# Own orders for the first and last pass of a two-block residual kernel, the modulator ahead of the gate in the prologue, and beta in the language table

### What does this kernel compute?

```python
# block 1 on x (128 sequences, 64 steps, 256 channels); D = 128 decays
ctx = causal_ema(x, tau_ctx)
wg = sigmoid(concat([x, ctx]) @ Wg.T + bg)
gated = x * wg
h1 = gelu(x @ Wn1.T + bn1)                        # 64 wide
mod = 0.5 + sigmoid(h1 @ Wn2.T + bn2)             # one per decay
traces = vmap(lambda tau, m: causal_ema(gated * m[..., None], tau))(tau_raws, mod)
temporal = einsum('dbtc,dc->btc', traces, softmax(blend, axis=0))
gate = sigmoid(temporal @ Wtemp.T + btemp)
soma = gelu(x @ Wsoma.T + bsoma)
out = (soma * gate) @ Wout.T
x = x + layernorm(out) * gamma + beta
# block 2: an adapter by language, one of 10 for each sequence
h = relu(x @ W1[lang] + b1[lang])
x2 = x + h @ W2[lang] + b2[lang]
x = x + layernorm(x2) * gamma2[lang] + beta2[lang]
```

### What does the change do?

The first and the last pass get functions of their own on each engine, with their own lists of fills, in place of the shared order with conditions. In the prologue the matmuls and activations of the modulator go ahead of the gate's, and the weights' preparation on ScalarE and GpSimd is put in another order. For the last tile SyncE reads the eight languages into registers once, and issues `w1`, then `w2`, then the store of the tile before, then `rows`. Beta is no longer added to x by GpSimd: it is added once to b2 and beta2 in the table of the ten languages, which goes to a table in device memory from which `rows` are loaded, and ScalarE adds it as a bias where it copies the turned y for the adapter.

```diff
+FIRST_ACT_FILLS = fills("""
+    grows:0-1 n1:0 n2:0-1 soma:0 carry:0-1 soma:1
+""")
+FIRST_DVE_FILLS = fills("""
+    lag0:0-1 modT:0 lag0:2-5 state0:0-3 lag0:6-8 lag1:0 state1:0-3 lag1:1-2 state2:0-3 lag1:3-8 carryT:0-2
+""")
+FIRST_HELD_FILLS = fills("""
+    wg:0-1
+""")
+LAST_ACT_FILLS = fills("""
+    grows:0-1 yT:0-1 w1:0 carry:0-1
+""")
+LAST_DVE_FILLS = fills("""
+    lag0:0-1 modT:0 lag0:2-8 state0:0-3 lag1:0-4 state1:0-3 state2:0-3 lag1:5-8 carryT:0-2
+""")
+LAST_HELD_FILLS = fills("""
+    temp:0-1 out:0-1 w2:0-1
+""")
...
-ACT_ORDER = ("hi0", "hi1", "soma", "hi2", "far1", "hi3", "far2", "hi4", "far3", "hi5", "hi6", "hi7", "hi8", "far4",
+ACT_ORDER = ("hi0", "hi1", "far1", "hi2", "soma", "hi3", "far2", "hi4", "far3", "hi5", "hi6", "hi7", "hi8", "far4",
              "far5", "far6", "far7", "b1")
...
+            def load_down_of(lang_q, q):
+                sp.dma_start(w1[:, q // 2, :, (q % 2) * H:(q % 2 + 1) * H],
+                             w1_d[bass.ds(lang_q, 1), :, :].rearrange("l (k c) a -> c (l k) a", k=EH)).then_inc(w1_loaded, 16)
+
+            def load_rows_of(lang_q, q):
+                half = slice((q % 2) * T, (q % 2 + 1) * T)
+                sp.dma_start(rows[half, q // 2, :, :].rearrange("t r c -> t (r c)"),
+                             table_d[bass.ds(lang_q, 1), :].to_broadcast([T, 3 * E])).then_inc(rows_loaded, 16)
+
+            def load_up_of(lang_q, q):
+                row_half = slice(q // PAIRS * H, (q // PAIRS + 1) * H)
+                sp.dma_start(w2[row_half, q % PAIRS, :], w2_d[bass.ds(lang_q, 1), :, :].rearrange("l a c -> (l a) c"))\
+                    .then_inc(w2_loaded, 16)
+
...
+            for k in range(EH):
+                sp.dma_start(betc[:, k:k + 1], beta_d.rearrange("(k c o) -> k c o", c=P, o=1)[k]).then_inc(const_loaded, 16)
+            sp.dma_start(table, rows_d.rearrange("l (r c) -> l r c", r=3)).then_inc(table_loaded, 16)
...
+                if s is FIRST:
+                    sp.wait_ge(table_ready, 1)
+                    sp.dma_start(table_d.rearrange("l (r c) -> l r c", r=3), table).then_inc(table_stored, 16)
+                    sp.wait_ge(table_stored, 16)
                 if s.heavy:
                     load_up(n)
+
+            def last_pass(s):
+                n = s.n
+                sp.wait_ge(y_ready, PAIRS * n)
+                sp.dma_start(xn[:], pair_rows(x_d, n)).then_inc(xn_loaded, 16)
+                languages = [language(n, q) for q in range(SEQ)]
+                sp.wait_ge(act_filled, s.act("w1") + 1)
+                for q in range(SEQ):
+                    load_down_of(languages[q], q)
+                sp.wait_ge(held_filled, s.held("w2", 1) + 1)
+                for q in range(SEQ):
+                    load_up_of(languages[q], q)
+                sp.wait_ge(out_ready, PAIRS * n)
+                sp.dma_start(pair_rows(out_d, n - 1), z[:]).then_inc(stored, 16)
+                for q in range(SEQ):
+                    load_rows_of(languages[q], q)
...
+            def first_pass(s):
+                lag_banks(s, 0, 0, 2)
+                pe.wait_ge(dve_const, dve_step("decays2"))
+                mod_turned(s)
+                lag_banks(s, 0, 2, 3)
+                front_soma(FILL, 0)
+                front_soma(FILL, 1)
+                g_rows(s, 0)
+                lag_banks(s, 0, 3, 5)
+                g_rows(s, 1)
+                lag_banks(s, 0, 5, 6)
+                front_n1(s)
+                states(s, 0)
+                front_mod(s)
+                biases_by_language()
+                lag_banks(s, 0, 6, 9)
+                lag_banks(s, 1, 0, 1)
+                front_gate(s, 0, 0)
+                states(s, 1)
+                front_soma(s, 0)
+                lag_banks(s, 1, 1, 3)
+                front_gate(s, 0, 1)
+                states(s, 2)
+                front_gate(s, 1, 0)
+                lag_banks(s, 1, 3, 8)
+                front_gate(s, 1, 1)
+                lag_banks(s, 1, 8, 9)
+                carried(s, 0)
+                carried(s, 1)
+                carried_T(s, 0)
+                carried_T(s, 1)
+                carried_T(s, 2)
+                front_soma(s, 1)
+
+            def last_pass(s):
+                lag_banks(s, 0, 0, 2)
+                mod_turned(s)
+                tail_temporal(s, 0)
+                lag_banks(s, 0, 2, 9)
+                g_rows(s, 0)
+                tail_temporal(s, 1)
+                states(s, 0)
+                g_rows(s, 1)
+                tail_out(s, 0)
+                tail_out(s, 1)
+                lag_banks(s, 1, 0, 5)
+                states(s, 1)
+                tail_yT(s, 0)
+                tail_yT(s, 1)
+                states(s, 2)
+                tail_w1(s)
+                lag_banks(s, 1, 5, 6)
+                tail_w2(s)
+                lag_banks(s, 1, 6, 9)
+                carried(s, 0)
+                carried_T(s, 0)
+                carried(s, 1)
+                carried_T(s, 1)
+                carried_T(s, 2)
+
...
+            pe.wait_ge(hidden_loaded, 16)
+            front_n1(FILL)
             pe.wait_ge(dve_const, DVE_SOFTMAX)
             for e in range(EH):
                 pe.transpose(vbank[3][:, e * P:(e + 1) * P], soma[1][:, e, 0:P], ident[:]).then_inc(pe_const, 1)
-            pe.wait_ge(hidden_loaded, 16)
-            front_n1(FILL)
-            first_gate(0)
             pe.wait_ge(mod_loaded, 16 * MOD_LOADS)
             front_mod(FILL)
+            first_gate(0)
             first_gate(1)
...
+                if s is SECOND and e == 0:
+                    act.wait_ge(const_loaded, 16 * CONST_LOADS)
                 act.wait_ge(act_filled, s.act("yT", e) + 1)
-                act.activation(yT[:, e, :], a_bank(s, "yT", e)[:], ACT.Copy).then_inc(act_taken, 1)
+                act.activation(yT[:, e, :], a_bank(s, "yT", e)[:], ACT.Identity, bias=betc[:, e:e + 1]).then_inc(act_taken, 1)
...
             def drain_turned(h):
                 act.wait_ge(act_filled, DRAIN.a0 + 2 * h + 1)
-                act.activation(yT[:, :, h * HALF:(h + 1) * HALF],
-                               abank[(DRAIN.phases[0] + 2 * h) % ACT_RING][:].rearrange("c (e t) -> c e t", e=EH), ACT.Copy)\
-                    .then_inc(act_taken, 1)
+                for e in range(EH):
+                    last = act.activation(yT[:, e, h * HALF:(h + 1) * HALF],
+                                          abank[(DRAIN.phases[0] + 2 * h) % ACT_RING][:, e * HALF:(e + 1) * HALF],
+                                          ACT.Identity, bias=betc[:, e:e + 1])
...
             lag_weight("hi1")
-            front_hidden(FILL)
+            front_mod(FILL)
+            mod_high(FILL)
+            front_gate(FILL, 0)
+            lag_weight("far1")
+            lag_weight("hi2")
             act.wait_ge(soma_loaded, 16)
             act.activation(ws[:, 0, :, :], ws_raw, ACT.Copy).then_inc(act_const, 1)
-            front_mod(FILL)
-            lag_weight("hi2")
-            mod_high(FILL)
-            front_gate(FILL, 0)
-            for name in ("far1", "hi3", "far2", "hi4"):
+            for name in ("hi3", "far2"):
...
-            def x_plus_beta(s):
-                m = s.n - 1
-                pool.wait_ge(xn_loaded, 16 * s.n)
-                pool.wait_ge(y_ready, PAIRS * m)
-                pool.tensor_tensor(xn[:], xn[:], bet0[:, None, :].to_broadcast([P, PAIRS, E]), ALU.add)\
-                    .then_inc(xbeta_ready, 1)
...
+            def first_pass(s):
+                add_lags(s, 0, 1, 4)
+                x_low(s)
+                add_lags(s, 0, 4, 7)
+                mod_low(s)
+                add_lags(s, 0, 7, 9)
+                add_lags(s, 1, 1, 9)
+
+            def last_pass(s):
+                add_lags(s, 0, 1, 9)
+                first_rstd(s, 0)
+                first_rstd(s, 1)
+                add_lags(s, 1, 1, 3)
+                y_sum(s, 0)
+                add_lags(s, 1, 3, 4)
+                y_sum(s, 1)
+                add_lags(s, 1, 4, 6)
+                second_rstd(s, 0)
+                add_lags(s, 1, 6, 9)
+                second_rstd(s, 1)
+
...
+            pool.wait_ge(const_loaded, 16 * CONST_LOADS)
+            pool.wait_ge(table_loaded, 16)
+            pool.tensor_tensor(table[:, ::2, :], table[:, ::2, :], bet0[0:NL, None, :].to_broadcast([NL, 2, E]), ALU.add)\
+                .then_inc(table_ready, 1)
+            first_pass(FIRST)
...
-                    dve.wait_ge(xbeta_ready, s.n)
+                    dve.wait_ge(xn_loaded, 16 * s.n)
...
+            def first_pass(s):
+                lag_products(s, 0, 0, 2)
+                decayed_rows(s)
+                lag_products(s, 0, 2, 3)
+                dve.wait_ge(pool_const, POOL_ALL)
+                languages()
+                lag_products(s, 0, 3, 6)
+                blended_states(s, 0, 0)
+                blended_states(s, 0, 1)
+                lag_products(s, 0, 6, 9)
+                lag_products(s, 1, 0, 1)
+                centred_output()
```

(149 more changed lines are left out.)

10 lines of the change are left out of this document (1 added, 9 removed).

### What did one profiled run look like?

One profiled execution on the slowest core, in us unless ns is written; L12 is line 12 of the kernel. 1 busy time (PEld: TensorE's weight loads), 2 busy tenths in 40 slices (PEclk: granted clock), 3 DMA queues, 4 the chain that ended last, 5 costly groups with the idle time before them and its releaser, 6 DMA issues.

```text
span 737.0 us, 16312 instructions
## 1 busy us (share of the span) xinstructions
PE 694.0 (94%) x5202; PEld 533.9 (72%) x5202; DVE 606.7 (82%) x1508; ACT 303.4 (41%) x578; POOL 566.2 (77%) x649
## 2 busy tenths in 40 slices
PE   6699999999999999999999999999999999998963
PEld 4477777778777777868777776877777677776742
DVE  5786797978979797897979789797978889798754
ACT  7433344354433525344443534434343443442121
POOL 3657778878787887878789787878979787886843
PEclk9899999999999999999999999999999999999886
DMA  4303124142432415243332514233241423324132
GB/s 129 86 3 115 58 58 144 48 142 70 121 109 66 137 51 151 61 127 101 84 118 55 158 55 136 88 96 106 59 158 54 134 86 101 105 55 140 48 116 71
DMA packets 79060, 70.04 MB, mean 95 GB/s; under 512 B 40307, under 2 KB 66686, under 8 KB 78974
## 3 DMA queue, kind: packets, MB, share of 16 engines
q1 hardware_dynamic: 78830, 68.86, 31.6%
q10 hardware_dynamic: 144, 0.13, 0.1%
HBM read 60.57 MB, written 8.39 MB: 94 GB/s over the span
## 4 chain that ended last, share of the span: by engine, by line
PE 36%; POOL 15%; DVE 13%; SPq 13%; issue 12%; DMA 7%; ACT 3%; DVEq 0%; POOLq 0%; ACTq 0%
POOL temporal L1082 10%; PE xbank L443 9%; PE vbank L443 9%; DMA xT<-in_xT 6%; SPq L350 6%; SPq L355 6%; PE vbank L644 5%; POOL xs L1050 4%; DVE prod L1205 3%; PE abank L596 2%; PE vbank L476 2%; DVE prod L1207 2%; DVE blended L1327 2%; ACT xs L887 2%; PE abank L589 2%
## 5 line engine op out<-in xcount | busy, mean ns | idle before, releaser
L1082 POOL TENSOR_TENSOR temporal<-temporal,prod 128x480 f32<-128x480 f32 (+14 forms) x480 | 351.0, 731 | 56.2 <-DVE prod L1207 16.9
L443 PE MATMUL vbank<-mods,lagw 128*128 128x512 f32 (+8 forms) x864 | 234.3, 385 | 2.2 <-DVE blended L1327 1.6
L443 PEld LDWEIGHTS vbank<-mods,lagw 128*128 128x128 f32 x864 | 148.1, 191 | 22.4 <-issue 8.5
L1205 DVE TENSOR_TENSOR prod<-vbank,g 128x480 f32<-128x480 f32 (+7 forms) x256 | 136.5, 533 | 19.8 <-PE vbank L476 19.1
L1327 DVE TENSOR_TENSOR blended<-vbank,bw 128x512 f32<-128x512 f32 x192 | 121.6, 683 | 27.5 <-PE vbank L644 27.5
L443 PE MATMUL xbank<-xs,wg 128*128 128x512 f32 x360 | 98.9, 410 | 0.0
L476 PE MATMUL vbank<-mod,lagw_far 128*128 128x32 f32 (+6 forms) x448 | 91.4, 285 | 0.0
L476 PEld LDWEIGHTS vbank<-mod,lagw_far 128*128 128x128 f32 x448 | 81.4, 191 | 4.7
L1105 POOL TENSOR_TENSOR rows<-y,rows 128x1024 f32<-128x1024 f32 x30 | 71.0, 2387 | 12.6 <-DVE y L1277 12.6
L443 PEld LDWEIGHTS xbank<-xs,wg 128*128 128x128 f32 x360 | 63.3, 189 | 16.5 <-issue 5.0
L1050 POOL TENSOR_TENSOR xs<-xT,xs 128x1024 fp32r<-128x1024 f32 x15 | 32.7, 2181 | 51.4 <-ACT xs L887 51.4
(11 more groups left out here) (137 smaller groups left out, 1096.2 us busy)
## 6 DMA issues: line engine op xcount, KB each, us to landing
rows<-in_rows SPq DMA_DIRECT2D x128, 192.0 KB, 3.2
w<-in_w SPq DMA_DIRECT2D x256, 64.0 KB, 2.6
xT<-in_xT SPq DMA_DIRECT2D x16, 512.0 KB, 3.9
xn<-in_x SPq DMA_DIRECT2D x16, 512.0 KB, 3.9
out_dram<-y SPq DMA_DIRECT2D x15, 512.0 KB, 3.1
blended<-in_wgT SPq DMA_DIRECT2D x1, 512.0 KB, 5.1
out_dram<-y SPq DMA_DIRECT2D x2, 256.0 KB, 2.2
blended<-in_wsT SPq DMA_DIRECT2D x1, 256.0 KB, 4.2
```

What stands on the lines that cost most here:

```text
L443: last = pe.matmul(out, w(a), x(b), start=start and i == 0, stop=stop and i == 2)
L1082: pool.tensor_tensor(to, to, frm, ALU.add).then_inc(lags_added, 1)
L1205: last = dve.tensor_tensor(to[:, :, NI * j:HT], bank[:, :, NI * j:HT], g[s.par][:, e, :, 0:HT - NI * j], ALU.mult)
```

### What were the times without the change?

| | before |
|---|---|
| time, median of 3 runs | 736.3 us (736.03 to 736.41) |
| profiled execution: time, span | 738.83 us, 737.0 us |
| TensorE busy | 694.0 us (94%) |
| VectorE busy | 606.7 us (82%) |
| GpSimd busy | 566.2 us (77%) |
| ScalarE busy | 303.4 us (41%) |
| mean granted clock of TensorE | 0.979 |
| chain of waits, by engine | TensorE 36%, GpSimd 15%, VectorE 13%, SyncE's queue 13%, issue 12%, DMA 7%, ScalarE 3% |
| TensorE busy, tenths in 40 slices | 6699999999999999999999999999999999998963 |
| granted clock, tenths in 40 slices | 9899999999999999999999999999999999999886 |

### What did the forecast say?

The prediction took TensorE to bound the middle of the kernel and counted gains only at the two ends: 5 + 7 = 12 us, from 736.3 to 724.3 us, with a range of 717 to 731 us.

### Did it help?

Change in run time: -1.5%.

| | before | after |
|---|---|---|
| time, median | 736.36 us (735.71 to 736.63, 6 runs) | 726.18 us (724.29 to 727.36, 6 runs) |
| ratio | | 0.9849, 95% interval 0.983 to 0.9869 |
| profiled execution: time, span | 738.83 us, 737.0 us | 726.88 us, 725.1 us |
| TensorE busy | 694.0 us (94%) | 691.3 us (95%) |
| GpSimd busy | 566.2 us (77%) | 532.5 us (73%) |

The account below looks back on a forecast made before the run.

Parts of the forecast that it names:

- 5, 7 and 0 us: Forecast gains: 5 us in prologue and first pass, 7 us in last pass and drain, nothing in the fourteen full passes.
- The middle: Fourteen full passes: bound by TensorE, so dropping GpSimd's beta addition of 2.36 us a pass was counted as nothing.
- The modulator ahead of the gate: Prologue: the modulator ahead of the gate lets the lag banks start about 2 us earlier.
- The wait of 4.53 us ahead of the first states: First pass: moving products around the languages and more lag banks ahead of the states recovers about 3 us of 4.53.
- The wait for the drain's weights: Drain: the second adapter matmul's 3.26 us wait for weights goes nearly whole, as they are loaded ahead of the store.
- The two waits on VectorE in the last pass: State wait of 2.44 us and 5.27 us before the drain: about 2 us each, from moving half the norm earlier.

### Why was the prediction right in its sum, and where its parts were off?

**The main cause.** The time fell by 11.1 us (ratio 0.9849; 10.2 us between the medians), and it fell at the two ends alone. In the traces the first pass ends 6.5 us earlier (the second pass begins at 58.74 in place of 65.27 us), the last pass and drain take 5.6 us less (68.8 in place of 74.4 us), and the fourteen passes between take 597.58 us in place of 597.32. The forecast was 5, 7 and 0 us, 724.3 us in all; 726.18 us was measured. With only the last pass put back the kernel stood at 0.9932 of before, with only the prologue and first pass put back at 0.9899: each end pays, and 0.9932 times 0.9899 is 0.983, close to the whole. That the sum came out so near is in part luck: the two ends miss by about 1.5 us, one to each side, and in the first a term that failed was made up by the clock, which the forecast had not priced.

**The middle was read rightly.** GpSimd lost 2.36 us a pass, 31.9 us in fourteen passes, and the passes did not get shorter. In none of eight traces, with beta added by GpSimd or without, do they differ from 597.3 us by more than 0.3. The chain of waits named GpSimd for 15% of the span, but TensorE was busy for 591.4 of the 597 us, and its one listed wait came to 0.42 us in the pass looked at. A share of the chain isn't a price.

**The modulator ahead of the gate, forecast at 2 us, is worth next to nothing by itself.** The lag banks did start 1.08 us earlier. With the new prologue alone the kernel took 0.9992 of the time before (0.9974 to 1.0011): the lag banks started at 17.86 us, but TensorE then waited 0.81 us for GpSimd's half of the soma weights and 2.41 us (1.89 before) for ScalarE's soma activation. Its second lag bank came 0.6 us later than before, and so did the states, behind a wait of 4.59 us. The step that failed is "TensorE starts earlier, so the pass ends earlier": what it waits for next was not asked. Whether the earlier start pays under the new order of the first pass, no run shows.

**The wait of 4.53 us ahead of the first states was forecast to give 3 us and gave more than that, through the clock.** It fell to 2.12 us. The forecast named both parts of that: TensorE, with more lag banks ahead of the states, reached them 0.6 us later, and VectorE had its products ready 1.8 us earlier. It no longer waits 1.42 us for the second lag bank, and its language arithmetic takes 1.9 us in place of 3.1. That VectorE's part weighs more fits the run with the language arithmetic alone put later, where the wait fell to 1.68 us with TensorE's old order. Behind the old wait TensorE ran at 0.51 of its clock for 6.6 us; behind the new one at 1.00. The pass's idle time on TensorE fell by 2.6 us (46.40 - 39.16 = 7.24 before, 40.90 - 36.24 = 4.66 after) and its busy time by 2.9 us, with the earlier start of 1.1 us that makes the 6.5, to 0.1 us. That the clock is a cost of its own was shown with the wait left in place and 16 matmuls that nobody reads put into it: the states started no earlier, the clock stayed at 1.00, and the second pass began 2.43 us earlier. The forecast saw low clocks in the profile and gave them no term; this made up for the prologue's 2 us that did not come.

**The wait for the drain's weights, forecast at 3.26 us, went whole, but not all of it came back as idle time.** SyncE's new order alone, with nothing else changed, removed it and gave 0.9916 (0.9893 to 0.9939), at least the wait's 0.9957. Before, the eight loads of `w2` went out behind the store and between those of `rows`, the last at 721.91 us; now they go out in one run of 5.7 us ahead of the store. In that run's trace the last pass and drain took 3.6 us less. TensorE's idle time fell by 1.7 us of that, as another wait, ahead of the drain, grew from 5.27 to 6.52 us; the rest is busy time at a higher clock (the last adapter matmuls took 1.08 us in place of 1.97). How much of the 6.2 us in the times is the clock's is not settled.

**The two waits on VectorE in the last pass, forecast at 2 us each, gave 1.9 and nothing.** The one ahead of the drain fell from 5.27 to 3.35 us, with the first half of the second norm ahead of the last products; it is 3.35 us in both traces with the new last pass, and 4.98 us or more in the six without, but no run moved the norm alone. The one ahead of the states (2.44 us) came back as 0.20, 0.94 and 1.30 us at the three groups of states: the products and blends that VectorE owes TensorE there were reordered, not taken away. The step that failed is that one reordering would shorten both waits. In the times the engines' new orders do not show beside SyncE's (0.9899 with both, 0.9916 with SyncE's alone).

**What stays open.** The size of the gain at the end depends on where the clock falls in the drain. The same new last pass took 68.8 us in the changed kernel and 64.8 us with the old first pass ahead of it, with TensorE idle for 17.9 and 18.5 us; the old one took 73.1 to 76.3 us in five traces. TensorE's idle time fell by 4.1 to 4.7 us in the two; the rest is busy time, at a mean clock of 0.89 and 0.96 where it was 0.83 before. No run held the clock up in the drain, and none had the engines' new last orders without SyncE's.

### What carries over to other kernels?

Price a wait of TensorE at a pass's edge as two things: its length, and the lower clock of the matmuls behind it, read from the granted clock of the stretch behind the wait; slow matmuls that only run into the next wait cost little. When an engine's work is moved earlier, look up what it and its consumer wait for next, or the gain turns into a longer wait further on; and move both engines' orders together. In a drain, look at what the load queue issues last and how long it takes to issue each: loads that the end waits for go ahead of stores and of loads that it needs later.

### What did the runs show of the hardware?

The granted clock fell to 0.51 (1.2 of 2.4 GHz) behind a wait of TensorE of 4.53 us, and stayed at 1.00 behind one of 2.12 us, and behind the same wait when matmuls that nobody reads filled all but 0.90 us of it. The Trainium skill, page "TensorE: Matmul & The Clock Gate", section "HAM oscillation — how this bites in real kernels", describes a matmul kernel that finds the array back at half rate after each wait for data and pays for it anew each time; the trace before agrees for its one wait (0.51 after 4.53 us). The length of the last wait does not settle it alone: behind a wait of 1.89 us the clock stood at 1.00 before and at 0.50 with the old prologue and first pass put back (26 to 29 us).

A VectorE instruction on 10 partitions of 128 elements, the cast of the language numbers, took 1.75 us before, 1.22 us after and 0.59 us where it stood later. Each time it started while a GpSimd instruction was running and ended with it. Before, that was a subtraction (timeline before):

```profile
27.27 2.17 POOL L1050 TENSOR_TENSOR xs<-xT,xs 128x1024 fp32r<-128x1024 f32 x1 [3.25 <-ACT xs L887]
...
27.76 1.75 DVE L1424 CAST y<-y 10x128 f32<-10x128 int32 x1
```

27.27 + 2.17 = 29.44 us, 27.76 + 1.75 = 29.51 us. In all eight traces the cast ends 0.07 to 0.09 us behind the GpSimd instruction that it started beside, though it takes from 0.59 to 1.82 us. The Trainium skill, page "Advanced Engine Details and Errata", section "Mode Summary", says that VectorE's second port to SBUF is shared with GpSimd, so that GpSimd's instructions and VectorE's two-port instructions block each other. These lines fit that; that the cast is such a two-port instruction no trace shows, and no run tested it by itself. It bears on the first pass: part of the 1.2 us that the language arithmetic lost fits a shorter GpSimd instruction beside it (1.14 us in place of 2.17).
